# Fewer and wider passes for ELU, and normalisation passes shared by two engines

## The edit

Four things are done. `ln_apply` puts tiles with an odd index on VectorE (one tensor_scalar, multiply and add) and leaves those with an even index on ScalarE; `ln_xpx` does it the other way round, and now waits for the pass of its own tile; whoever waited for the last tile waits for the last two. In `passB` the ELU of the query and the key half is done in one go of 2 x 512 elements: two ScalarE passes, both into one f32 scratch of two tiles, and one VectorE scalar_tensor_tensor (maximum with 0, then add), where there were three ScalarE passes and one add for each half. The value difference `vdp` has two places that take turns.

```diff
--- before.py
+++ after.py
@@ -413,16 +413,28 @@
             return settle, (settle if xpx else None)
 
         def ln_apply(i, dst, mrn, extra_waits, tag):
-            return ac(lambda e, i=i, dst=dst: e.activation(
-                out=xn_tm[:, dst, :], in_=x_tm[:, i, :], func=AF.Identity,
-                scale=stats[:, i, 5:6], bias=stats[:, i, 6:7]),
+            if i % 2 == 0:
+                return ac(lambda e, i=i, dst=dst: e.activation(
+                    out=xn_tm[:, dst, :], in_=x_tm[:, i, :], func=AF.Identity,
+                    scale=stats[:, i, 5:6], bias=stats[:, i, 6:7]),
+                    waits=[mrn] + list(extra_waits), tag=f"{tag}xn{i}")
+            return dv(lambda e, i=i, dst=dst: e.tensor_scalar(
+                out=xn_tm[:, dst, :], in0=x_tm[:, i, :],
+                scalar1=stats[:, i, 5:6], scalar2=stats[:, i, 6:7],
+                op0=ALU.mult, op1=ALU.add),
                 waits=[mrn] + list(extra_waits), tag=f"{tag}xn{i}")
 
-        def ln_xpx(i, opr, tag):
-            return ac(lambda e, i=i: e.activation(
-                out=x_tm[:, i, :], in_=x_tm[:, i, :], func=AF.Identity,
-                scale=stats[:, i, 7:8], bias=stats[:, i, 6:7]),
-                waits=[opr], tag=f"{tag}xpx{i}")
+        def ln_xpx(i, opr, apl, tag):
+            if i % 2 == 1:
+                return ac(lambda e, i=i: e.activation(
+                    out=x_tm[:, i, :], in_=x_tm[:, i, :], func=AF.Identity,
+                    scale=stats[:, i, 7:8], bias=stats[:, i, 6:7]),
+                    waits=[opr, apl], tag=f"{tag}xpx{i}")
+            return dv(lambda e, i=i: e.tensor_scalar(
+                out=x_tm[:, i, :], in0=x_tm[:, i, :],
+                scalar1=stats[:, i, 7:8], scalar2=stats[:, i, 6:7],
+                op0=ALU.mult, op1=ALU.add),
+                waits=[opr, apl], tag=f"{tag}xpx{i}")
 
         def fm_transpose_group(g, buf, src_tiles, xn_m, tag, guard_from=None):
             miles = []
@@ -438,7 +450,7 @@
                                        512 * dci + 128 * t + 128]
                         in_ = xn_tm[:, src_tiles[t], 128 * dc:128 * dc + 128]
                         trs.append((out, in_))
-                w = [xn_m[-1]] if xn_m else []
+                w = list(xn_m)
                 tm = tr_group(bnk, trs, waits=w, tag=f"{tag}tr{half}")
                 eng = "vector" if half % 2 == 0 else "scalar"
                 if eng == "vector":
@@ -472,14 +484,14 @@
             f1_ldrs = None
         w_ka = LKA.fin()
         xn_m = [ln_apply(i, i, mrn, [], tag=f"b{b}ln1_") for i in range(NT)]
-        xpx_m = None
-        for i in range(NT):
-            xpx_m = ln_xpx(i, opr, tag=f"b{b}ln1_")
+        xpx_all = [ln_xpx(i, opr, xn_m[i], tag=f"b{b}ln1_") for i in range(NT)]
+        xpx_m = xpx_all[-2:]
 
         kproj_m = []
         for g in range(NG):
             fm_m, _ = fm_transpose_group(g, g % 2, [4 * g + t for t in range(4)],
-                                         [xn_m[4 * g + 3]], tag=f"b{b}a1g{g}")
+                                         xn_m[4 * g + 2:4 * g + 4],
+                                         tag=f"b{b}a1g{g}")
             for ec in range(NC):
                 bnk = ec % 2
                 mms = [(warena[:, 1, dc, 128 * ec:128 * ec + 128],
...
@@ -660,7 +674,7 @@
                 xn_mg = [ln_apply(4 * g + t, t, mrn2, aw, tag=f"{tag}g{g}")
                          for t in range(4)]
                 fm_m, tr_last = fm_transpose_group(
-                    g, buf, [0, 1, 2, 3], [xn_mg[-1]], tag=f"{tag}g{g}")
+                    g, buf, [0, 1, 2, 3], xn_mg[-2:], tag=f"{tag}g{g}")
                 st_["tr_prev"] = tr_last
                 if g + 1 < NG:
                     gc = dv(lambda e, buf=buf: e.tensor_copy(
@@ -832,7 +846,7 @@
                 xn_mg = [ln_apply(4 * G + t, t, mrn3, aw, tag=f"{tag}g{G}")
                          for t in range(4)]
                 fm_m, tr_last = fm_transpose_group(G, buf, [0, 1, 2, 3],
-                                                   [xn_mg[-1]], tag=f"{tag}g{G}")
+                                                   xn_mg[-2:], tag=f"{tag}g{G}")
                 tr_prev = tr_last
                 ev_m = []
                 for u, wm, bcol in ((0, w_qb, 4), (1, w_kb, 5), (2, w_vb, 6)):
@@ -977,26 +991,21 @@
                     gcol = dsm[:, 2, h:h + 1]
                     adbuf = adbuf_a if h % 2 == 0 else adbuf_b
                     sc_m = sc_pe[h]
-                    el_m = []
-                    for u in range(2):
-                        a1 = ac(lambda e, u=u, h=h: e.activation(
-                            out=t1f, in_=sqkv[:, u, h, :], func=AF.Relu,
-                            scale=-1.0),
-                            waits=[("sPE", sc_m[1])] + buf_war.get("t1f", []),
-                            tag=f"{tag}tr1_{G}_{h}_{u}")
-                        a2 = ac(lambda e: e.activation(out=t2f, in_=t1f,
-                                                       func=AF.Exp, scale=-1.0),
-                                waits=[a1] + buf_war.get("t2f", []),
-                                tag=f"{tag}tr2_{G}_{h}_{u}")
-                        a3_ = ac(lambda e, u=u, h=h: e.activation(
-                            out=t1f, in_=sqkv[:, u, h, :], func=AF.Relu),
-                            waits=[a2], tag=f"{tag}tr3_{G}_{h}_{u}")
-                        tm_ = dv(lambda e, u=u, h=h: e.tensor_tensor(
-                            out=sqkv[:, u, h, :], in0=t1f, in1=t2f, op=ALU.add),
-                            waits=[a3_], tag=f"{tag}tr4_{G}_{h}_{u}")
-                        buf_war["t1f"] = [tm_]
-                        buf_war["t2f"] = [tm_]
-                        el_m.append(tm_)
+                    t12 = xn_tm.ap()[:, 14:16, :].bitcast(F32)
+                    squ = sqkv[:, 0:2, h, :]
+                    a1 = ac(lambda e, h=h: e.activation(
+                        out=t12, in_=squ, func=AF.Relu, scale=-1.0),
+                        waits=[("sPE", sc_m[1])] + buf_war.get("t1f", []),
+                        tag=f"{tag}tr1_{G}_{h}")
+                    a2 = ac(lambda e: e.activation(out=t12, in_=t12,
+                                                   func=AF.Exp, scale=-1.0),
+                            waits=[a1], tag=f"{tag}tr2_{G}_{h}")
+                    el = dv(lambda e, h=h: e.scalar_tensor_tensor(
+                        out=squ, in0=squ, scalar=0.0, in1=t12,
+                        op0=ALU.max, op1=ALU.add),
+                        waits=[a2], tag=f"{tag}tr4_{G}_{h}")
+                    buf_war["t1f"] = [el]
+                    el_m = [el, el]
                     sktr = tr_group(3, [(pbb[3][:, 128 * t:128 * t + 128],
                                          sqkv[:, 1, h, 128 * t:128 * t + 128])
                                         for t in range(4)],
@@ -1040,19 +1049,23 @@
                         nm = mm_group(3, nq, waits=maug_ready + [el_m[1], skte],
                                       tag=f"{tag}nm{G}_{h}_{lc}")
                         num_read_m.append(nm)
-                        vdm = dv(lambda e, h=h, lc=lc: e.scalar_tensor_tensor(
-                            out=vd_b, in0=pb[3].ap()[:, 128:256],
-                            scalar=rcp[:, lc, 1:2],
-                            in1=xn_tm[:, 4 + lc, 128 * h:128 * h + 128],
-                            op0=ALU.mult, op1=ALU.subtract),
-                            waits=[nm, gqb] + buf_war.get("vd", []),
-                            tag=f"{tag}vd_{G}_{h}_{lc}")
+                        vdp = xn_tm.ap()[:, 12, 128 * (lc % 2):
+                                         128 * (lc % 2) + 128]
+                        vdm = dv(lambda e, h=h, lc=lc, vdp=vdp:
+                                 e.scalar_tensor_tensor(
+                                     out=vdp, in0=pb[3].ap()[:, 128:256],
+                                     scalar=rcp[:, lc, 1:2],
+                                     in1=xn_tm[:, 4 + lc, 128 * h:128 * h + 128],
+                                     op0=ALU.mult, op1=ALU.subtract),
+                                 waits=[nm, gqb] + buf_war.get(("vd", lc % 2), []),
+                                 tag=f"{tag}vd_{G}_{h}_{lc}")
                         mb = 6 + h // 4
-                        def fmd(e, h=h, lc=lc, mb=mb, st=mdelta_first[mb]):
+                        def fmd(e, h=h, lc=lc, mb=mb, vdp=vdp,
+                                st=mdelta_first[mb]):
                             return e.matmul(
                                 pb[mb].ap()[:, 128 * (h % 4):128 * (h % 4) + 128],
                                 xn_tm[:, 8 + lc, 128 * h:128 * h + 128],
-                                vd_b, start=st,
+                                vdp, start=st,
                                 stop=(h % 4 == 3 and lc == 3))
                         mw = [vdm, skte]
                         if mdelta_first[mb] and mb in bank_war and bank_war[mb]:
@@ -1061,7 +1074,7 @@
```

(10 more changed lines are left out.)

## The computation

```python
x = x + attn_a(layernorm(x))      # softmax attention over 2048 tokens, one head of 1024
x = x + ffn(layernorm(x))         # token mix, sigmoid gate, relu squared
x = x + attn_b(layernorm(x))      # 8 heads, 4 segments of 512 tokens, carried memory (M, z)
x = x + ffn(layernorm(x))
# in attn_b, for each segment and head:
sq = elu(qs) + 1.0
sk = elu(ks_) + 1.0
a_mem = (sq @ M) / (sq @ z + EPS)
v_delta = vs - (sk @ M) / (sk @ z + EPS)
M_new = M + sk.T @ v_delta
z_new = z + sk.sum(axis=2)
a = gate * a_mem + (1.0 - gate) * softmax_causal(qs @ ks_.T / sqrt(128)) @ vs
```

## Where the time went without the edit

| | before |
|---|---|
| time, median of 3 runs | 10398.02 us |
| the 3 runs | 10437.97, 10116.7, 10398.02 us |
| the profiled execution: time | 10116.7 us |
| its span on the slowest core | 10115.0 us |
| TensorE busy | 5177.9 us, 51% |
| ScalarE busy | 3297.2 us, 33% |
| VectorE busy | 2781.5 us, 27% |
| mean granted TensorE clock | 0.71 |

### Profiler output for the unedited kernel

One profiled execution on the slowest core, in us unless ns is written; L12 is line 12 of the kernel. 1 busy time (PEld: TensorE's weight loads), 2 busy tenths in 40 slices (PEclk: granted clock), 3 DMA queues, 4 the chain that ended last, 5 costly groups with the idle time before them and its releaser, 6 DMA issues.

```text
span 10115.0 us, 82762 instructions; the slowest of 8 cores (10091.0 to 10115.0 us)
## 1 busy us (share of the span) xinstructions
PE 5177.9 (51%) x26688; PEld 2457.2 (24%) x26688; DVE 2781.5 (27%) x6237; ACT 3297.2 (33%) x6242; POOL 8.6 (0%) x14
## 2 busy tenths in 40 slices
PE   3856344435585634443558663444354866344436
PEld 1323122112232311211223231221122323122113
DVE  1124122233112412223311242222331124222233
ACT  4222333331422233333142223333414222333341
POOL 0000000000000000000000000000000000000000
PEclk8978555557797855555779886555577988655558
DMA  2010000001101000001110101000111010100010
GB/s 67 17 34 28 22 1 1 21 30 42 58 17 34 24 27 1 1 17 34 40 61 17 34 15 35 1 1 17 34 36 65 17 34 15 35 1 1 17 34 34
DMA packets 69442, 257.00 MB, mean 25 GB/s; under 512 B 7584, under 2 KB 7584, under 8 KB 69024
## 3 DMA queue, kind: packets, MB, share of 16 engines
q1 hardware_dynamic: 50592, 184.60, 5.5%
q10 hardware_dynamic: 18432, 67.12, 2.1%
HBM read 218.14 MB, written 33.55 MB: 25 GB/s over the span
## 4 chain that ended last, share of the span: by engine, by line
PE 43%; ACT 20%; DVE 16%; DMA 10%; issue 10%; DVEq 1%; ACTq 0%; SPq 0%
PE pb L170 35%; PE pb L183 6%; DVE a L684 4%; ACT xn_tm L416 3%; ACT ptbuf L923 2%; PE pb L934 2%; DMA x_tm<-x 2%; ACT ebuf L894 2%; ACT warena L305 2%; DVE a L994 2%; DVE xn_tm L1043 2%; ACT xn_tm L991 2%; ACT xn_tm L987 2%; ACT xn_tm L982 1%; DVE a L677 1%
## 5 line engine op out<-in xcount | busy, mean ns | idle before, releaser
L170 PE MATMUL pb<-a,warena 128*128 128x512 bf16 x6144 | 1430.2, 394 | 351.0 <-DVE a L684 156.4
L170 PE MATMUL pb<-xn_fm,warena 128*128 128x512 bf16 x5120 | 1175.3, 393 | 77.6 <-ACT xn_fm L450 51.5
L351 ACT ACTIVATE junkb<-x_tm 128x1024 bf16<-128x1024 f32 x256 | 270.7, 1057 | 1947.8 <-DMA x_tm<-x 686.5
L170 PEld LDWEIGHTS pb<-a,warena 128*128 128x128 bf16 x6144 | 610.9, 101 | 1148.9 <-issue 504.7
L183 PE MATMUL pb<-identb,xn_tm 128*128 128x128 bf16 x2304 | 244.3, 281 | 1142.7 <-ACT xn_tm L416 989.0
L170 PE MATMUL pb<-ebuf,warena 128*128 128x512 bf16 x2048 | 523.3, 421 | 415.2 <-DVE a L748 388.5
L170 PEld LDWEIGHTS pb<-xn_fm,warena 128*128 128x128 bf16 x5120 | 511.8, 101 | 729.1 <-issue 172.5
L183 PE MATMUL pb<-identb,ebuf 128*128 128x128 bf16 x2304 | 285.7, 261 | 722.7 <-DVE ebuf L908 722.7
L183 PE MATMUL pb<-identb,a 128*128 128x128 bf16 x1024 | 111.0, 260 | 921.9 <-DVE a L994 898.7
L170 PE MATMUL pb<-a 128*128 128x128 bf16 (+4 forms) x2560 | 468.3, 272 | 135.5 <-DVE xn_tm L1005 62.2
L170 PE MATMUL pb<-xn_tm,ptbuf 128*128 128x512 bf16 x2048 | 469.4, 383 | 69.9 <-DVE ptbuf L566 69.9
(11 more groups left out here) (103 smaller groups left out, 5508.5 us busy)
## 6 DMA issues: line engine op xcount, KB each, us to landing
out<-x_tm SPq DMA_DIRECT2D x64, 512.0 KB, 2.7
warena<-wkfT ACTq DMA_DIRECT2D x48, 512.0 KB, 3.3
warena<-wrT SPq DMA_DIRECT2D x48, 512.0 KB, 3.6
warena<-wvfT SPq DMA_DIRECT2D x48, 512.0 KB, 3.3
x_tm<-x SPq DMA_DIRECT2D x48, 512.0 KB, 3.3
warena<-wqaT SPq DMA_DIRECT2D x24, 512.0 KB, 4.3
warena<-wkaT ACTq DMA_DIRECT2D x24, 512.0 KB, 3.4
warena<-wqb SPq DMA_DIRECT2D x24, 512.0 KB, 4.7
```

The lines of the kernel that those rows point to most:

```text
L170: return e.matmul(out, lhsT, rhs, start=st, stop=sp)
L351: s2m = ac(lambda e, i=i: e.activation(out=junkb.ap(), in_=x_tm[:, i, :], func=AF.Square, accum_out=stats[:, i, 1:2]), waits=w + buf_war.g ...
```

## Forecast, written ahead of the run

The prediction took a serial chain between engines, with no engine full, to bound the kernel. Terms of 280, 79 and 35 us sum to 394, and 10116 less 394 gives about 9720 us; it predicted 9730 us, range 9620 to 9960.

## Timing with the edit

Faster: a run takes 3.2% less time than it did.

| | before | after |
|---|---|---|
| time, median | 10383.06 us of 13 runs | 9845.76 us of 12 runs |
| quickest run | 10110.18 us | 9794.6 us |
| the profiled execution: span | 10115.0 us | 9901.0 us |
| mean granted TensorE clock, slowest core | 0.711 | 0.707 |

Like compared with like, the ratio is 0.9684, with a 95% interval of 0.9632 to 0.9736: 3.2% faster, clearly. The prediction's 9730 us was counted from a before of 10116.7 us and so means a ratio of 0.962, just outside that interval. Part of the executions of either kernel are some per cent slower with a lower clock on some cores, which is why both medians lie above the times compared; the profiled execution after has a little of it on cores 4 to 7.

The account below looks back on a forecast made before the run.

Parts of the forecast that it names:

- What bounds the kernel: Second attention: a serial chain with no engine full, one head taking 26.88 us and the ELU cycle's 5.73 us all in it.
- the shorter ELU cycle: Second attention: 3.55 us replace 5.73, 2.2 us a head times 128 heads, 280 us.
- Normalisation of the first attention: First attention: sixteen of 32 ScalarE passes move to VectorE, saving 19.7 us a sequence, 79 us.
- the feared case: Normalising passes moved to VectorE cost 2.5 us each, so the first attention's gain is gone and 36 later groups lose 3 us each.
- third term: Other 48 groups of four tiles: the first group of each of 12 stages saves 2.5 us, about 35 us in all.
- The second place for the value difference: Value difference: saves nothing, as the next product has to wait for the bank's other reader anyway.
- The strongest way to miss: VectorE passes at 2.5 us and a combined operation at 3 us: time near 10060 us; chance of within 2% 0.08.

## Afterwards

### Why the prediction was right in direction and too large in size

**What bounds the kernel: right.** The prediction took the second attention for a serial chain, in which every microsecond cut from ELU comes off the time. It did: a head took 24.59 us instead of 26.87, and TensorE's wait for the last ELU operation fell from 898.7 to 608.3 us.

**The main cause of the 3.2% gain is the shorter ELU cycle**, five operations fewer in the chain of each of 128 heads and no wait of one half for the other's scratch: 3.44 us instead of 5.73. The second attention went from 1155.6 to 1080.9 us a sequence on core 0, 4 times 74.7, 299 us. With the fused ELU alone on the kernel before it was 1155.4 to 1081.0. The prediction said 280 us for this term, from 1.29 us for the combined operation (it took 1.22) and 1.05 for each wide pass (1.06 to 1.07). The 1.29 came from a line through two rows of unlike operations, the one of 128 columns with a source in PSUM and the one of 512 without, so that it came so near is partly luck. The change is made of fewer and wider instructions; the changed kernel with ELU done by halves (two ScalarE passes and one VectorE operation of 512 columns for the query and for the key half, each half with its own scratch) shows that width is not needed for the gain, as its heads are 0.12 us shorter still. What counts is that the third pass and the shared scratch are gone.

**Normalisation of the first attention: right, a little too large.** 79 us were predicted, from 16 passes of 1.23 us. The passes start every 1.14 us when they follow each other (16 in 18.2 us), so the term is 18.1 us a sequence, 72 in all, up to the start of the projection. With the sharing of the passes alone the whole stage was 15.3 us (core 0) and 17.3 us (core 1) shorter, and the whole kernel was 1.2% faster (0.9884). On VectorE they took 0.81 us, far from the 2.5 us of the feared case. The Trainium skill ("VectorE: DVE Perf Modes", section "What auto-detection actually checks") says that the engine takes a double rate for an operation with a single source when source and destination are in SBUF and their outermost non-unit dimensions are both even or equal. The trace agrees as far as it goes, with 807 ns for 1024 f32 columns here against 1224 ns for the ELU operation of 1024 columns, which has two sources.

**The start of the other stages: the step that failed.** The prediction's third term gave them 35 us of gain, for the passes taken off ScalarE, and took the rest of these stages as fixed. They are not: their start is a chain of weight loads, each a DMA and then a ScalarE conversion, and a step of it went from 4.45 and 4.47 us (core 0, core 1) to 4.79 and 5.07. On core 1 the first feed-forward stage went from 403.8 to 407.8 us and the second from 468.6 to 472.4, where the passes moved away should have made both shorter; on core 0 they still became 2.8 and 2.5 us shorter. The plainest measure is the kernel before with the fused ELU alone, beside the kernel before on one chip: its steps went from 4.40 and 4.43 to 4.79 and 5.07 us, both feed-forward stages became longer with nothing changed in them (401.6 to 406.9 and 465.2 to 471.5 us on core 0, 402.0 to 412.1 and 465.6 to 479.3 on core 1), and of 292 us gained in the heads 54 and 118 were given back.

The changed kernel is 93.5 us longer on core 0 and 166.3 on core 1 than the kernel with ELU by halves, whose steps are 4.39 and 4.42 us. ELU itself is 15 of these, and since the two were not traced beside each other, and the kernel before differs by 31.5 and 35.8 us between the two occasions, about 45 to 80 and 115 to 150 us go with the steps. It is an estimate by what is left over.

So the term was not too large in what it counted; it lacked a price. In the kernel by halves, where the steps stay short, core 0 is 454 us shorter than the kernel before on the same chip (10079.2 to 9625.2): 308 in the heads, 81 in the first attentions, and about 55 in the rest of the other stages, where 35 were predicted.

**The second place for the value difference: right.** It brings nothing: 24.59 us a head with it and without it. The reason given, that the next product waits for the bank's other reader, was not tested.

**The strongest way to miss** was slow passes on VectorE and a combined operation of 3 us. Neither came. The danger was elsewhere, in DMA steps that the change doesn't touch in the code.

**The point of reference.** The 9730 us were counted from the profiled execution of 10116.7 us, which makes a ratio of 0.962. Set against the median of the three executions then known, 10398.02 us, the same number reads as 6.4% faster, twice what was measured, and the sum of 394 us doesn't support that. The medians themselves are 5.2% apart (10383.06 and 9845.76) and the like-for-like ratio is 3.2%. Where the executions of one kernel differ by several per cent, a forecast should be a ratio first.

Why the last packets of each load come later in every build with a wide ELU instruction is not shown. The chip is excluded (4.40 and 5.07 us were measured on one), and so is the execution of the ELU (the steps are long before the first one). The length of the program is not it as far as was tried: 256 instructions that do nothing, put ahead of ScalarE's list, and 512 or 2048 ahead of GpSimd's left the steps long. Nor is a wide ELU the only thing that lengthens a step: with the shared normalisation alone it was 4.67 and 4.62 us, with the packets late in another way.

### What to carry to other kernels

In a serial chain between engines, first take out whole passes and the waits on a shared scratch, then look at what follows the last pass: here halves on both engines, each overlapping with the other engine's next half, beat the wide form (a cycle of 3.29 against 3.44 us). After any change compare the stages that it should not have touched, on every core; of a gain of 292 us, 54 to 118 us were given back in stages where no line had changed. Where loads go through one staging place, each step's DMA latency is on the path, and 0.35 to 0.6 us in each of some 180 steps is as much as a good change elsewhere brings.

### What was not expected of the hardware

The same 512 KB load, with the same number of packets of the same mean duration (0.199 us), took 2.97 us from issue to its last packet's end in one build and 3.68 in another on the same chip and the same core. The 112th of its 128 packets came at 2.64 and 2.67 us; the last four of the slower build came one at a time, 0.155 us apart. So neither the mean packet nor the first 112 showed that the load landed later. The delay differs between even and odd cores (steps of 4.79 and 5.07 us), and it came back in all seven builds with a wide ELU instruction, on at least three chips.

VectorE's combined operation on 512 columns took 692 ns with one bf16 and one f32 source in SBUF, and 751 ns on the same size in the token mix (L684 before), where all is bf16 and the first operation multiplies by a per-partition scalar. Why the two differ was not tested.
